# Correcting the solution of a triangular system with two f16 products instead of correcting the inverse

## What was changed

The full residual E, the product C, the corrected inverse UF and the f32 product D are gone, and so is the last T level, which only E needed. In their place the right hand side R is scaled and rounded to f16 (R16), DA = U R16 is taken to f16 (D16), RS = N D16 - D16 is formed, with N in two f16 parts, r16 = scaled R + RS is the residual, DB = U r16, and Db = DB + D16. PD and QS trade places (QS is copied by ScalarE, then VectorE scales it and adds PD), and QS, Q, UB and SU move to other places in TensorE's list. Two copies of N's parts are kept. Splitting h into hTh and hTl goes from VectorE to ScalarE (high part) and GpSimd (low part), and the scaling of xt from VectorE to GpSimd (two operations). The scale is computed once, from the row squares of Wv, with a few small operations in the first stage, and undone in the tables of the gates and norms.

```diff
...
-ESC = 1024.0
+VSC = 2.0 ** 18
...
-PAIR_USES = [("G", "b"), ("C", "c"), ("KS", "c"), ("K", "a"), ("D", "c"), ("PD", "c"), ("QS", "c"), ("SU", "c"),
-     ("Q", "a"), ("UB", "b"), ("X0", "b"), ("KT", "a"), ("T0", "b"), ("U0", "b"), ("V", "a"), ("X1", "b"),
-     ("T1", "b"), ("U1", "b"), ("QT", "a"), ("X2", "b"), ("QK", "b"), ("T2", "b"), ("U2", "b"), ("GT", "a"),
-     ("X3", "b"), ("T3", "b"), ("OT", "c"), ("U3", "b"), ("E", "b")]
+PAIR_USES = [("G", "b"), ("KS", "c"), ("K", "a"), ("DA", "c"), ("QS", "c"), ("RS", "c"), ("Q", "a"), ("DB", "c"),
+     ("PD", "c"), ("UB", "b"), ("SU", "c"), ("X0", "b"), ("KT", "a"), ("T0", "b"), ("U0", "b"), ("V", "a"),
+     ("X1", "b"), ("T1", "b"), ("U1", "b"), ("QT", "a"), ("X2", "b"), ("QK", "b"), ("T2", "b"), ("U2", "b"),
+     ("GT", "a"), ("X3", "b"), ("OT", "c"), ("U3", "b")]
...
-    UF = cutd()
...
-    Nhi, Nlo, Nbd, Tm, Um, Em = (cutd(F16) for _ in range(6))
+    Nhi, Nlo = ([cutd(F16) for _ in range(2)] for _ in range(2))
+    Nbd, Tm, Um, R16, D16, r16 = (cutd(F16) for _ in range(6))
...
-    ident4 = c2.enter_context(nc.sbuf_tensor("ident4", [P, HH, P], F16))
...
             if C:
                 for f in range(2):
-                    pe.wait_ge(read("E"), at("E", c, f))
-                    pe.wait_ge(read("U3"), at("U3", c, f))
-                    heads("C", tau, f, c, col(Em), col(Um))
-                for f in range(2):
                     wait(pe, read("SU"), at("SU", c - 1, f))
...
                     heads("KS", tau, f, c, col(khT[q]), col(St))
...
-                f = n % 2
-                if C and n < 2:
-                    pe.wait_ge(read("KS"), at("KS", c, f))
-                    pe.wait_ge(read("C"), at("C", c, f))
-                    heads("D", tau, f, c, col(UF), col(Rb))
-                elif C and n < 4:
-                    pe.wait_ge(read("D"), at("D", c, f))
+                if C and n == 0:
+                    for f in range(2):
+                        pe.wait_ge(sem("R16"), upto(c, f))
+                        pe.wait_ge(read("U3"), at("U3", c, f))
+                        heads("DA", tau, f, c, col(Um), col(R16))
+                if C and n in (0, 1):
+                    heads("QS", tau, n, c, col(qT[q]), col(St))
+                if C and n == 2:
+                    pe.wait_ge(sem("Nlo"), c + 1)
+                    for f in range(2):
+                        pe.wait_ge(read("DA"), at("DA", c, f))
+                        claim(pe, "RS", tau, f)
+                        o = ps("RS", f)
+                        mm(o, negid16[:], hh(D16, f), start=True, stop=False, skip_group_check=True)
+                        for j in range(HH):
+                            h = f * HH + j
+                            oj = o[:, j * P:j * P + P]
+                            mm(oj, col(Nhi[q])(h), col(D16)(h), start=False, stop=False, skip_group_check=True)
+                            ins = mm(oj, col(Nlo[q])(h), col(D16)(h), start=False, stop=(j == HH - 1),
+                                     skip_group_check=True)
+                        ins.then_inc(made("RS"), 1)
+                if A and n == 3:
+                    project("Q", tau, 0, 0, q)
+                if C and n == 4:
+                    for f in range(2):
+                        pe.wait_ge(read("RS"), at("RS", c, f))
+                        heads("DB", tau, f, c, col(Um), col(r16))
+                if A and n == 4:
+                    project("Q", tau, 1, 0, q)
+                if C and n >= 5:
+                    f = n - 5
+                    pe.wait_ge(read("DB"), at("DB", c, f))
                     pe.wait_ge(read("QK"), at("QK", c, f))
                     heads("PD", tau, f, c, col(Pm[q]), col(Db))
-                elif C and n < 6:
-                    heads("QS", tau, f, c, col(qT[q]), col(St))
-                elif C and n == 6:
-                    pe.wait_ge(sem("kw"), c + 1)
-                    heads("SU", tau, 0, c, col(kw[q]), col(Db))
-            if C:
-                heads("SU", tau, 1, c, col(kw[q]), col(Db))
-            if A:
-                for f in range(2):
-                    project("Q", tau, f, 0, q)
             if Bs:
                 pe.wait_ge(sem("Tbd"), b + 1)
                 for f in range(2):
                     heads("UB", tau, f, b, col(Tm), lambda h: ident16[:])
+            if C:
+                pe.wait_ge(sem("kw"), c + 1)
+                for f in range(2):
+                    heads("SU", tau, f, c, col(kw[q]), col(Db))
             for lv in range(NLV):
...
-                        products(f"T{lv}", tau, f, lv, 0, Um, xm(lv), Tm if added else None)
+                        if lv < NLV - 1:
+                            products(f"T{lv}", tau, f, lv, 0, Um, xm(lv), Tm if added else None)
                     for f in range(2):
                         products(f"U{lv}", tau, f, lv, 1, xm(lv), Um, Um if added else None)
...
-            if Bs:
-                pe.wait_ge(sem("Nlo"), b + 1)
-                for f in range(2):
-                    pe.wait_ge(read("T3"), at("T3", b, f))
-                    claim(pe, "E", tau, f)
-                    o = ps("E", f)
-                    mm(o, negid16[:], hh(Tm, f), start=True, stop=False, skip_group_check=True)
-                    mm(o, ident16[:], ident4[:].rearrange("p h c -> p (h c)"), start=False, stop=False,
-                       skip_group_check=True)
-                    for j in range(HH):
-                        h = f * HH + j
-                        oj = o[:, j * P:j * P + P]
-                        mm(oj, col(Nhi)(h), col(Tm)(h), start=False, stop=False, skip_group_check=True)
-                        ins = mm(oj, col(Nlo)(h), col(Tm)(h), start=False, stop=(j == HH - 1), skip_group_check=True)
-                    ins.then_inc(made("E"), 1)
...
             if Bs:
                 for f in range(2):
                     act.wait_ge(read("G"), at("G", b, f))
-                    wait(act, made("E"), at("E", b - 1, 1))
-                    wait(act, sem("Nlo"), b)
-                    a_.copy(hh(Nhi, f), hh(N32, f)).then_inc(sem("Nhi"), 1)
-            if A:
-                for f in range(2):
+                    wait(act, made("RS"), at("RS", b - 2, 1))
+                    a_.copy(hh(Nhi[p], f), hh(N32, f)).then_inc(sem("Nhi"), 1)
+            for f in range(2):
+                if A:
                     wait(act, made("KT"), at("KT", a - 1, 1))
                     wait(act, sem("kw"), a)
                     take("K", a, f, kbuf, ACT.Silu)
+                if C:
+                    act.wait_ge(read("KS"), at("KS", c, f))
+                    wait(act, made("DA"), at("DA", c - 1, f))
+                    a_.activation(hh(R16, f), hh(Rb, f), ACT.Copy, scale=vscale[:, 0:1]).then_inc(sem("R16"), 1)
             for n in range(BLK - 1):
                 if Bs:
                     act.wait_ge(sem("sub_made"), (BLK - 1) * b + n + 1)
                     a_.copy(Tp[:].rearrange("p h c -> p (h c)"), SUB[:, 0:H * BLK]).then_inc(sem("sub"), 1)
-                f = n % 2
+                if C and n == 0:
+                    for f in range(2):
+                        wait(act, made("RS"), at("RS", c - 1, f))
+                        wait(act, read("DB"), at("DB", c - 1, f))
+                        take("DA", c, f, D16)
...
-                if C and n < 2:
-                    wait(act, made("SU"), at("SU", c - 1, f))
-                    take("D", c, f, Db)
-                elif C and n < 4:
-                    wait(act, made("OT"), at("OT", c - 1, f))
-                    take("PD", c, f, Ob)
-            if A:
-                for f in range(2):
+                if A and n == 2 and (not isinstance(tau, int) or a + 1 < T):
+                    act.wait_ge(sem(f"hT_in{p}"), 8 * (a + 1 - p) + 16)
+                    wait(act, made("GT"), at("GT", a - 1, 1))
+                    a_.copy(hTh[:, p, :], hT[:, p, :]).then_inc(sem("hT_high"), 1)
+                if C and 3 <= n < 5:
+                    wait(act, made("OT"), at("OT", c - 1, n - 3))
+                    take("QS", c, n - 3, Ob)
+                if A and n >= 5:
                     wait(act, made("QT"), at("QT", a - 1, 1))
                     wait(act, sem("qsq"), a)
-                    take("Q", a, f, qbuf, ACT.Silu)
+                    take("Q", a, n - 5, qbuf, ACT.Silu)
...
+                    wait(act, made("DB"), at("DB", b - 1, f))
                     take("UB", b, f, Um)
...
-                    for f in range(2):
+                    for f in range(2 if lv < NLV - 1 else 0):
                         take_blocks("T", lv, b, f, Tm, 0)
...
-            if Bs:
-                for f in range(2):
-                    wait(act, made("C"), at("C", b - 1, f))
-                    take("E", b, f, Em, scale=ESC)
...
-            def split(t, k):
-                dve.wait_ge(sem(f"hT_in{k}"), 8 * (t - k) + 16)
-                wait(dve, made("GT"), at("GT", t - 2, 1))
```

(162 more changed lines are left out.)

4 lines of the change are left out of this document (removed).

## The computation

```python
q = l2norm(silu(h @ Wq)); k = l2norm(silu(h @ Wk)); v = silu(h @ Wv)
beta = sigmoid(h @ Wb); alpha = exp(-exp(A_log) * softplus(h @ Wa + dt_bias))
def step(Sst, inp):
    q_t, k_t, v_t, a_t, b_t = inp
    Sst = Sst * a_t[..., None, None]
    kv = einsum('bhd,bhde->bhe', k_t, Sst)
    delta = (v_t - kv) * b_t[..., None]
    Sst = Sst + einsum('bhd,bhe->bhde', k_t, delta)
    o_t = einsum('bhd,bhde->bhe', q_t, Sst) * scale
    return (Sst, o_t)
o = rms_norm(o) * o_norm_w * silu(h @ Wg);  y = o @ Wo
```

## Baseline

| what | before |
|---|---|
| time, median of 3 runs | 2662.21 us (2660.41 to 2665.71) |
| span of the profiled execution, first to last instruction | 2654.4 us |
| PE busy in the span | 2429.8 us (92%) |
| VectorE / GpSimd / ScalarE busy | 2117.4 (80%) / 1688.2 (64%) / 1591.5 us (60%) |
| mean granted TensorE clock | 0.974 of full speed |

### One profiled run, no edit

The page is one execution under the profiler, slowest core; times in us unless marked ns, Lnnn a source line. Parts: engine busy times, 40 slices in busy tenths (PEclk is TensorE's granted clock), DMA queues, the critical chain, the costliest instruction groups (busy, mean ns, idle before and its releaser), DMA issues. The chain is left out here.

```text
span 2654.4 us, 74545 instructions
## 1 busy us (share of the span) xinstructions
PE 2429.8 (92%) x26132; PEld 2149.5 (81%) x26132; DVE 2117.4 (80%) x3982; ACT 1591.5 (60%) x3809; POOL 1688.2 (64%) x1395
## 2 busy tenths in 40 slices
PE   6499999999999999999999999999999995894687
PEld 5388888888888888888888888888888885784455
DVE  7578888888888888888888888888888874663998
ACT  2366666666666666666666666666666662552344
POOL 5466666666666666666666666666666672331566
PEclk9899999999999999999999999999999997996899
DMA  5000000000000000000000000000000000332122
GB/s 167 23 22 24 22 22 22 22 22 22 22 22 22 22 22 22 22 22 22 22 22 22 22 22 22 22 22 23 22 22 24 24 18 28 93 118 63 36 71 64
DMA packets 117090, 88.94 MB, mean 34 GB/s; under 512 B 6601, under 2 KB 108113, under 8 KB 117042
## 3 DMA queue, kind: packets, MB, share of 16 engines
q1 hardware_dynamic: 108434, 84.12, 10.4%
q10 hardware_dynamic: 8448, 4.20, 0.5%
q0 software_dynamic: 160, 0.02, 0.0%
HBM read 67.07 MB, written 21.23 MB: 33 GB/s over the span
## 5 line engine op out<-in xcount | busy, mean ns | idle before, releaser
L735 ACT ACTIVATE arena<-bank 128x512 f32<-128x512 f32 (+1 forms) x1408 | 792.5, 597 | 418.4 <-PE bank L571 276.8
L558 PE MATMUL bank<-arena 128*128 128x128 f32 (+1 forms) x7680 | 984.1, 278 | 1.4 <-DVE arena L867 1.4
L558 PEld LDWEIGHTS bank<-arena 128*128 128x128 f32 (+1 forms) x7680 | 882.0, 186 | 2.6 <-DVE arena L867 1.7
L934 DVE TENSOR_TENSOR arena<-bank,mask 128x256 f16<-128x256 f32 x512 | 197.5, 417 | 237.3 <-PE bank L583 233.0
L583 PE MATMUL bank<-arena 128*128 128x64 f16 x6144 | 320.0, 193 | 29.1 <-DVE arena L896 26.3
L583 PEld LDWEIGHTS bank<-arena 128*128 128x128 f16 x6144 | 281.1, 98 | 78.5 <-issue 32.5
L1027 POOL TENSOR_TENSOR arena<-bI,arena 128x1024 f32<-128x1024 f32 x64 | 151.0, 2359 | 230.0 <-DVE arena L945 230.0
L747 ACT CAST arena<-bank 32x128 f16<-32x128 f32 (+1 forms) x768 | 213.2, 293 | 53.1 <-PE bank L583 42.2
L974 POOL TENSOR_TENSOR arena<-arena,maskbd 128x512 f16<-128x512 f16 x128 | 146.0, 1162 | 131.4 <-ACT arena L755 131.4
L592 PE MATMUL bank<-ident,arena 128*128 128x128 f32 x1536 | 209.3, 280 | 16.1 <-DVE arena L918 8.8
L888 DVE SCALAR_TENSOR_TENSOR arena<-bank,cur,arena 128x128 f32<-128x128 f32 x512 | 144.0, 344 | 81.5 <-PE bank L558 76.5
(11 more groups left out here) (265 smaller groups left out, 5701.9 us busy)
## 6 DMA issues: line engine op xcount, KB each, us to landing
alb<-scratch_al SPq DMA_DIRECT2D x64, 512.0 KB, 3.8
arena<-in_L_attn_x SPq DMA_DIRECT2D x8, 512.0 KB, 4.1
scratch_hT<-arena ACTq DMA_DIRECT2D x16, 256.0 KB, 3.0
hT<-scratch_hT SPq DMA_DIRECT2D x64, 64.0 KB, 3.5
xt<-in_L_attn_x SPq DMA_DIRECT2D x64, 64.0 KB, 3.1
scratch_xp<-xpt SPq DMA_DIRECT2D x64, 64.0 KB, 1.6
arena<-in_L_attn_x SPq DMA_DIRECT2D x16, 256.0 KB, 2.9
arena<-scratch_xp SPq DMA_DIRECT2D x16, 256.0 KB, 3.3
```

The costliest lines, as they stand in the source:

```text
L558: ins = mm(ps(name, f)[:, j * P:j * P + P], lhs(h), rhs(h), start=(j == 0), stop=(j == HH - 1), skip_group_check=True)
L735: a_.activation(hh(dst, f), ps(name, f), func, scale=scale).then_inc(read(name), 1)
L934: v.tensor_tensor(hh(xm(lv), f).rearrange("p (h g c) -> p h g c", h=HH, c=2 * s)[:, :, :, 0:s], ps(f"X{lv}", f)[:, 0:BANK // 2].rearrange( ...
```

## Forecast, written ahead of the run

TensorE was taken to bound the pipeline: 5.6 us of new idle time against 2.5 gained, +3 us a pass, lowered to +2.4 (+154 us over 64 passes) plus a few us for the scale: 2815 us, range 2610 to 2890.

## Measured

The kernel now needs 10.8% more time.

The changed kernel takes 2949.7 us (median, 2947.1 to 2953.1) against 2661.7 us: a ratio of 1.108 (95% interval 1.107 to 1.110), 288 us or 4.5 us a pass over 64 passes slower. The profiled execution took 2947.2 us, with a span of 2945.5 us.

What follows compares the result with a forecast made beforehand.

Steps and rivals of the forecast that it cites:

- VectorE's product behind X0: After UB, T0 waits while VectorE does two series of 2.14 us, PD's and SU's, before X0: 1.2 us a pass.
- That TensorE bounds the pipeline: Whole pipeline: TensorE busy 323.65 of 330 us over ten passes, about 0.6 us idle a pass; every other engine has slack.
- waits would outweigh the work saved: TensorE, per pass: 5.6 us of new idle time against 2.5 gained; slower given chance 0.67.
- The work saved: TensorE's list: fewer or cheaper products, f16 for f32, E, C and T3 gone; about 2.0 us a pass saved.
- an earlier first SUB: Pass's end: VectorE loses slow work there, so the next SUB starts some 0.5 us sooner.
- The five waits: New TensorE idle time at DA, DB, UB, T0 and AUX, 5.6 us a pass in all.
- the rounded right hand side (DA): SUB loop: DA's second half waits for the last of ScalarE's K, R16, K, R16: about 1.5 us idle.
- the residual (DB): SUB loop: DB waits for the residual, behind the sum over keys and the copies: about 0.9 us.
- the output's copies (AUX): Pass's end: AUX follows OT directly with E gone between them: about 1.2 us, estimated from the copies.
- UB's wait: After the SUB products: UB waits for the 1.19 us mask product with only half of PD to cover it: 0.8 us.
- the clock: TensorE's granted clock in the pipeline: the prediction gave no term for a change in it.
- The cut at the end: Final sum: +3 us a pass lowered to +2.4 as likeliest, because some waits will overlap or shrink.

## Looking back

### Why the kernel became slower, and where the prediction was right and wrong

**The main cause.** New waits in TensorE's list cost more than the products that went. TensorE bounds this kernel; its idle time went from 0.6 to 5.4 us a pass, a pass from 33.0 to 37.6 us (1000 to 1600 us), and the kernel from 2662 to 2950 us (ratio 1.108). The largest part is a meeting of two other engines. VectorE's mask product, which makes the blocks that UB (the transposition that starts U) reads, runs against GpSimd's scaling of the keys (the key product); it took 2.33 us instead of 1.19, TensorE waited for it, and its clock fell behind the wait in some passes. With nothing taken away and only the work moved to GpSimd (the low part of h, the scaling of xt) put later in GpSimd's list, the kernel took 2822.8 us where the changed kernel would take 2944 on that chip: 121 us. The next part is the correction's own chain: with DA and DB no longer reading the results that they wait for, the stretch of the seven short SUB products fell by 1.15 us a pass, 74 us. These two edits together, with three quarters of VectorE's addition of PD (the output's part from the tile's own deltas) left out as well, bring the time to 2726.8 us, ratio 1.026: three quarters of the loss. The other quarter was not taken apart by runs. The waits left there are those of AUX, the product with Wo, for ScalarE's copies of its input (0.84 us a pass), of DB for a copy of QS (0.56), of the first T products for VectorE's product behind X0 (0.55), and of the last U products for ScalarE's copies (0.4). AUX's is one that E, now gone, used to stand over; no run put that cover back.

**That TensorE bounds the pipeline, and that waits would outweigh the work saved: right.** VectorE and ScalarE had slack before and have more now; shorter lists on them bought nothing.

**The work saved.** The prediction put 2.0 us a pass for fewer products and 0.5 us for an earlier first SUB. The first was near: TensorE's weight loads are busy 27.1 us a pass in the kernel with all three edits and 27.3 in the one with GpSimd's work put later, which both have the changed kernel's number of products and stay at full clock from 160 to 2200 us, against 29.1 in the kernel before. The busy time of the products doesn't show it (31.2 us a pass with all three edits, 32.3 before); ends of products are modelled, and the end of the last one before a wait counts as busy. The second was too large: from K's first product to the first SUB the time fell from 1.72 to 1.50 us.

**The five waits.** They were forecast at 1.5 us for the rounded right hand side (DA), 0.9 for the residual (DB), 0.8 for the mask product (UB), 1.2 for VectorE's product behind X0 and 1.2 for the output's copies (AUX), 5.6 in all. TensorE's loads in the changed kernel wait 1.3, 0.7, 1.9, 1.1 (at full clock) and 1.05 us: 6.1. Places and causes were right, and four sizes near, 0.65 us too large together.

**The step that failed: UB's wait, 0.8 us forecast, 1.9 measured.** The prediction carried over the mask product's 1.19 us to a new schedule. That product reads two operands in SBUF. By itself it takes 0.69 us; where GpSimd's key product started first it ended 0.55 us after that one, before the change and after it. Before, the key product had 0.64 us left when the mask product began; now it starts only 0.02 to 0.20 us ahead of it, and the mask product takes 2.2 to 2.4 us. The key product came to stand there because the low part of h had moved into GpSimd's list, where it waits 3.7 us for ScalarE's high part, and with the scaling of xt stood ahead of the operations on the keys. With both merely placed later in that list the mask product took 0.69 us. That kernel's ratio is 1.0626, or about 2828 us beside 2661.7, close to the 2815 us that was forecast.

The page "SBUF — State Buffer" of the Trainium skill, section "Who interferes with whom", says that a VectorE instruction with two SBUF inputs contends with GpSimd's reads, and that whichever issues first blocks the other; the trace agrees, in both orders (in the kernel whose DA and DB don't wait, the mask product starts first in every second pass: 0.69 us, and the key product takes 2.39 instead of 1.90). The page "Perfetto Trace Analysis" of the Trainium skill, section "Optimizing Scalar/DVE Operations", warns that moving work between those two might not help because of that port; here it did harm.

**The term that was put at nothing: the clock.** The prediction took TensorE's full clock for granted, as the kernel before shows it (granted clock 1.00 in the pipeline). Behind UB's wait the granted clock falls to 0.51 of full speed (the 1.2 GHz level) in 24 of 61 passes, and SU takes 3.58 us instead of 2.00. From UB to the first T product these passes take 5.64 us instead of 4.47, 0.46 us a pass on average. In the kernel with GpSimd's work put later the clock stays at 1.00 there.

**The cut at the end.** The raw sum was +3 us a pass, 190 us in all (about 2852 us). It was then cut to +2.4 because "some of these waits will overlap or shrink"; no row said which. They did not overlap: they stand one behind the other in one list, and with all three edits each stretch of the pass shrank by as much as with its own edit alone. Four of them were smaller, by about what was cut, which is luck. An account from these rows, not from runs, of the distance from 2.4 to the measured 4.5 us: UB's wait (1.1), the clock (0.46), the last U products' wait that nobody forecast (0.4) and the earlier SUB (0.3) make 2.3 us, 0.2 more than the distance.

### What to carry to other kernels

In a list that runs in order, a product is worth its time only if nothing behind it was waiting under its cover; before taking it away, ask what each following instruction waits for, and add those waits in full. When an operation moves to another engine, look at what it delays there and which neighbour it now meets: here three short operations (0.46, 0.40 and 0.40 us), the first with a late input, put ahead of a chain on GpSimd, cost some 120 us. The mean duration of an operation can hold such a meeting in it; find out what it takes alone before it is carried to another schedule. And a sum of terms from rows should not be shaded towards the middle without a row that says why.

### What the runs showed of the hardware that was not expected

The same VectorE product of two SBUF operands (the mask product, 128x1024 f16) took 0.69 us by itself, 1.19 us beside the end of a GpSimd operation and 2.2 to 2.4 us when one of 1.90 us started up to 0.20 us ahead of it. Where it started first itself, by as little as 0.03 to 0.06 us, it took 0.69 us. No wait is listed for this; the operation itself is long. The low part of h had met GpSimd in the same way before the change, where no wait of TensorE's products names it: on VectorE it took 2.4 us, beginning together with a GpSimd operation of 2.36 us, and on GpSimd it takes 0.46 us.

```profile
L839 DVE TENSOR_TENSOR hTl<-hT,hTh 128x128 fp32r<-128x128 f32 x64 | 153.2, 2393 | 2.2
```

GpSimd shows what looks like the other side: an operation on 128x8 numbers that took 0.20 us before (the square of a small table) takes 2.06 us in the changed kernel, where its 0.77 to 2.83 lies inside VectorE's scan from 0.54 to 2.84 us of the same pass. No run moved it.

```profile
1000.54 2.30 DVE L969 TENSOR_TENSOR_SCAN arena<-alb,bI 128x1024 f32<-128x1024 f32 x1
...
1000.77 2.06 POOL L1057 TENSOR_TENSOR small<-small 128x8 f32<-128x8 f32 x1
```

TensorE's granted clock fell to half behind waits of 1.7 us, in some passes and not in others with the same wait (1.72 and 1.76 us both occur on either side). With that wait at 0.2 us or less and the others left as they were, 0.9 us at most, it stayed at full speed from 160 to 2200 us.
